# One-hots of sources on GpSimd instead of VectorE in the build of a count matrix (graph network, one Trainium2 core)

### What does this kernel compute?

```python
def layer0(x, src, dst, W, b):
    src, dst = with_self_loops(src, dst)
    norm = dinv[src] * dinv[dst]
    xw = x @ W
    return relu(segment_sum(xw[src] * norm[:, None], dst) + b)
...
def layer3(x, W1, b1, W2, b2, edge_index):
    dst, nbr = edge_index[0], edge_index[1]
    agg = segment_sum(x[nbr], dst, num_segments=n)
    cnt = segment_sum(ones, dst, num_segments=n)
    return x @ W1.T + b1 + (agg / maximum(cnt, 1)[:, None]) @ W2.T + b2
```

### Which lines change?

GpSimd makes the source one-hots, one operation for each work item in place of one for eight, and signals each finished group of eight as VectorE did. It waits for the same counts of `built`. VectorE's loop keeps the cell one-hots alone, so it no longer waits for a place in the ring of source one-hots. Rings, sizes, types and the order of TensorE's and ScalarE's work stay.

```diff
@@ GpSimd, behind the gathers of the edge rows
             pool.wait_ge(meta_ready, 1)
 
+            def make_low_hot(g):
+
+                for j in range(GRP):
+                    ins = pool.tensor_scalar(at_place[:, g % 4, j, :], iota_b, columns[:, 0, g * GRP + j:g * GRP + j + 1],
+                                             None, ALU.is_equal)
+                ins.then_inc(low_hot, 1)
+
+            pool.wait_ge(built, 1)
+            for g in range(NI // GRP):
+                if g >= 4:
+                    pool.wait_ge(built, (g - 3) * GRP + 1)
+                make_low_hot(g)
+
             pool.sem_inc(kept, 2)
@@ VectorE
-            def make_low_hot(g):
-
-                shape3 = [P, GRP, P]
-                v.tensor_tensor(at_place[:, g % 4, :, :], iota_b.unsqueeze(1).to_broadcast(shape3),
-                                columns[:, 0, g * GRP:(g + 1) * GRP].unsqueeze(2).to_broadcast(shape3),
-                                ALU.is_equal).then_inc(low_hot, 1)
-
             v.wait_ge(built, 1)
-            for g in range(NI // GRP):
-                if g >= 4:
-                    v.wait_ge(built, (g - 3) * GRP + 1)
-                make_low_hot(g)
-                for i in range(g * GRP, (g + 1) * GRP):
-                    if i >= 4:
-                        v.wait_ge(built, i - 2)
-                    v.tensor_scalar(cells[:, i % 4, :], cell_row, columns[:, 1, i:i + 1], None,
-                                    ALU.is_equal).then_inc(cell_hot, 1)
+            for i in range(NI):
+                if i >= 4:
+                    v.wait_ge(built, i - 2)
+                v.tensor_scalar(cells[:, i % 4, :], cell_row, columns[:, 1, i:i + 1], None,
+                                ALU.is_equal).then_inc(cell_hot, 1)
```

### What does the profiler show before the change?

The page is one execution under the profiler, slowest core; times in us unless marked ns, Lnnn a source line. Parts: engine busy times, 40 slices in busy tenths (PEclk is TensorE's granted clock), DMA queues, the critical chain, the costliest instruction groups (busy, mean ns, idle before and its releaser), DMA issues.

```text
span 2145.9 us, 27983 instructions
## 1 busy us (share of the span) xinstructions
PE 1594.8 (74%) x6952; PEld 1160.2 (54%) x6952; DVE 1224.4 (57%) x3066; ACT 886.1 (41%) x2889; POOL 534.3 (25%) x582
## 2 busy tenths in 40 slices
PE   5845566569999999976787778787730703899998
PEld 3632222227878787844555556555510502788887
DVE  7567787883111111126999999999977704422222
ACT  1223565652323232310777667775747703500000
POOL 0010000000000000007777777777401363100000
PEclk8656776779999999986999998999875856999999
DMA  4001332324767676637777777777630120144442
GB/s 156 0 20 62 127 153 123 153 93 148 223 200 225 201 220 206 215 97 252 242 242 240 238 238 232 238 241 239 204 126 0 61 50 21 62 163 166 166 166 75
DMA packets 177707, 337.13 MB, mean 157 GB/s; under 512 B 19089, under 2 KB 122907, under 8 KB 168219
## 3 DMA queue, kind: packets, MB, share of 16 engines
q1 hardware_dynamic: 141867, 222.07, 30.8%
q0 software_dynamic: 35712, 113.55, 17.5%
HBM read 236.31 MB, written 99.66 MB: 157 GB/s over the span
## 4 chain that ended last, share of the span: by engine, by line
PE 51%; DVE 24%; issue 14%; ACT 5%; DVEq 2%; DMA 2%; POOL 1%; ACTq 1%; SPq 0%; POOLq 0%
PE ps L1130 13%; PE ps L1021 12%; DVE maskT L1378 5%; PE ps L1058 5%; DVE acc L1541 4%; PE ps L1069 3%; DVE mask L1366 3%; PE ps L1005 3%; PE ps L975 3%; PE ps L992 2%; PE ps L996 2%; PE ps L889 1%; ACT arena L806 1%; DVE pairs L1517 1%; POOL arena L643 1%
## 5 line engine op out<-in xcount | busy, mean ns | idle before, releaser
L643 POOL DMA_INDIRECT arena<-vq_table,srcT x416 | 421.6, 1014 | 169.1 <-issue 99.4
L806 ACT ACTIVATE arena<-arena 128x64 f32<-128x64 f32 x1664 | 398.5, 334 | 0.4
L1058 PE MATMUL ps<-aux,maskT 128*128 x832 | 252.4, 433 | 57.6 <-DVE maskT L1496 49.7
L1069 PE MATMUL ps<-arena,mask 128*128 128x260 f32 x832 | 254.2, 420 | 30.9 <-DVE acc L1541 20.3
L1021 PE MATMUL ps<-acc,arena 128*128 128x256 f32 x1150 | 274.2, 379 | 0.0
L1130 PE MATMUL ps<-acc,arena 128*128 128x257 f32 x1250 | 271.1, 380 | 0.5 <-DVEq L1749 0.5
L975 PE MATMUL ps<-maskT,mask 128*128 128x400 bf16 x600 | 177.7, 437 | 117.6 <-DVE maskT L1378 84.0
L1130 PEld LDWEIGHTS ps<-acc,arena 128*128 128x128 f32 x1250 | 237.4, 190 | 34.2 <-DVEq L1749 0.9
L1058 PEld LDWEIGHTS ps<-aux,maskT 128*128 128x128 f32 x832 | 169.0, 214 | 121.1 <-issue 97.7
L1021 PEld LDWEIGHTS ps<-acc,arena 128*128 128x128 f32 x1150 | 209.6, 190 | 44.7 <-issue 22.5
L766 ACT COPY mask<-ps 128x512 f32<-128x512 f32 (+1 forms) x175 | 94.0, 540 | 326.6 <-PE ps L1005 305.5
(11 more groups left out here) (327 smaller groups left out, 2027.4 us busy)
## 6 DMA issues: line engine op xcount, KB each, us to landing
arena<-counts SPq DMA_DIRECT2D x25, 1600.0 KB, 6.7
counts<-mask SPq DMA_DIRECT2D x150, 256.0 KB, 2.9
counts_t<-aux SPq DMA_DIRECT2D x23, 1600.0 KB, 5.2
arena<-counts_t SPq DMA_DIRECT2D x23, 1600.0 KB, 7.6
pairs<-dst_rows SPq DMA_DIRECT2D x104, 256.0 KB, 4.8
vq_table<-arena SPq DMA_DIRECT2D x26, 256.0 KB, 2.0
arena<-vq_table,srcT POOLq DMA_INDIRECT x416, 4.3
l_table<-acc SPq DMA_DIRECT2D x13, 264.0 KB, 2.2
```

Of the source, the lines that this page charges most:

```text
L643: pool.indirect_dma_start(out=slots[:, i % SLOTS, :], out_offset=None, in_=vq_table, in_offset=bass.IndirectOffsetOnAxis(ap=srcT[:, i:i + ...
L806: ins = nc.scalar.mul(rows, rows, slots[:, i % SLOTS, D + h:D + h + 1])
L1058: mm = pe.matmul(ps[:, q % 3, n * D:(n + 1) * D], maskT[:, s % 2 * QUAD + q % 2 * 2 + n, :], aux[:, bass.ds(tiles[q % 4 * 2 + n], 1), :].r ...
L1069: pe.matmul(ps[:, 3 + i % 3, 0:D + H], mask[:, i // GRP % 2, i % GRP, :], slots[:, i % SLOTS, 0:D + H], start=True, stop=True).then_inc(v_ ...
```

### How fast was the old version?

| | |
|---|---|
| measured time, median of three | 2147.63 us |
| the profiled execution's own time | 2147.66 us |
| its span | 2145.9 us |
| busy: PE / DVE / ACT / POOL | 1594.8 / 1224.4 / 886.1 / 534.3 us |
| the build of the counts | about 187 to 481 us of the span |

### What did the forecast say?

VectorE was taken to bound the build of 294 us; with GpSimd taking turns, 0.327 + 0.25 = 0.577 us an item makes the stage 346 us, the change +52 us: 2200 us, range 2080 to 2250.

### What happened to the run time?

Run time went up by 3.0%.

The changed kernel takes 2212.29 us (median of four, 2209.61 to 2213.35) against 2147.13 us before on the same chip: 1.0301 times the time, 95% interval 1.0283 to 1.0319. It is 65 us slower. The profiled execution of the kernel after has a span of 2210.2 us, 64.3 us more than before.

What follows compares the result with a forecast made beforehand.

Steps and rivals of the forecast that it cites:

- GpSimd would keep up by itself, 0.25 us an operation: Count matrix build: 600 GpSimd operations of 128x128, priced from its initialisations at 0.25 us an item, 150 us in all.
- they take turns: Build: VectorE's cell one-hot and GpSimd's operation exclude each other; 0.577 us an item, stage 346 us, change +52 us.
- VectorE bounds the stage, and the 91 us alone would win up to 96 us: Build: VectorE's one-hots total 254 us; without 91.3 us of source one-hots the stage needs about 198 us.
- little of the 53 us of waiting is left to be won: Build: VectorE's 53 us of waiting for TensorE follow the 1.2 us source one-hot; with turn-taking little is left to win.
- the change added no work behind it: After the count matrix build: nothing changes behind the stage.

### Why the prediction had the time and missed several of its steps

**The main cause.** GpSimd needs about 0.60 us for each 128x128 source one-hot, and there are 600: 361 us, in a stage that took 294 us. It was busy without a break, VectorE stood idle for 172 us, and the build ended 69 us later; the kernel went from 2147.1 to 2212.3 us. With VectorE's cell one-hots left out from the fifth on, GpSimd still took 0.58 us for each and the kernel 2197.4 us. So GpSimd's own speed is the cause; working beside VectorE adds 15 us.

**Forecast 2200 us, slower, range 2080 to 2250.** The time came out at 2212 us. The sum behind it was 0.327 us for a cell one-hot plus 0.25 us for a source one-hot, in turns, 0.577 us an item. Measured was 0.601 us an item, but it is a single term, GpSimd's own. That a sum of two wrong terms came within 0.024 us of it is luck.

**The step "GpSimd would keep up by itself, 0.25 us an operation" was wrong by more than a factor of two.** It was taken from initialisations (an iota of 128 elements in 0.23 us, a select in 0.28 us), and the real operation reads a tensor, takes a scalar from memory and compares. Without VectorE's one-hots beside it the operation takes 0.58 us. With one operation of 1024 elements in place of eight of 128 it took 2.97 us, so 2.6 ns an element and 0.26 us for the instruction: the initialisations come near the second part and show nothing of the first. The Trainium skill, GPSIMD Engine Reference, section 4.1, has GpSimd at "roughly line-rate" for one input; these 2.6 ns an element disagree, since VectorE passed 1024 elements with two inputs in 1.218 us, 1.2 ns an element with its fixed cost, and the measurement decides.

**The step "they take turns" was right in kind and far too large in size.** In the changed kernel VectorE's cell one-hot took 0.354 us on average in place of 0.319 us, and GpSimd's operation 0.60 us in place of the 0.58 us that it needs without them. With the source one-hots shared out group by group, full turns would have given some 2270 us, and the kernel took 2144.8 us. Beside GpSimd operations of 2.97 us single cell one-hots took up to 1.196 us. 73 of the 85 that took over 0.5 us ended 0.12 us after an operation of GpSimd's, while 149 of under 0.4 us lay wholly inside one. The Trainium skill, SBUF — State Buffer, "Who interferes with whom", says that of GpSimd and VectorE in a 2-port mode the second to issue is blocked for the whole instruction of the first. No run shows whether the cell one-hot is in such a mode; what it shows is a block, but one that lasted 1.2 us at most beside operations of 3 us.

**The step "VectorE bounds the stage, and the 91 us alone would win up to 96 us" was wrong, and this did not show in the time.** With the source one-hots left out on both engines after the first four groups the kernel took 2140.1 us, 7 us less than before. The sum of busy times, 162.7 + 91.3 = 254 us, counts overlap twice: with the waits of 53.2 us beside it, it is more than the 294 us of the stage. Records of neighbouring cell one-hots overlap, four of 0.32 us that wait for nothing take 1.02 us, and the time in which VectorE was busy at all is 240.8 us. Its own work in a group of eight items is 1.13 us for the source one-hots and 8 x 0.23 us for the cells, 3.0 us of 3.92 us.

What sets the pace is a chain between two engines: source one-hots 1.13 us, TensorE's start behind them 0.90 us, its first product, and the four cell one-hots that the ring of four had no place for, each behind a product. With TensorE at its lower clock the last two are 0.53 and 1.3 us and the group takes 3.9 us, at its upper clock 3.4 us. Groups in which TensorE's load of eight bank numbers took over 1.4 us in place of 0.59 us, 23 of the 75, take 4.5 us. The usual load was hidden under the source one-hots. Take these away, and the load comes to light in their place. ScalarE's copying and clearing then hold 31% of the chain in place of 12%, and what they alone would allow was not tried.

Two runs show the chain. With the load moved behind the wait for the source one-hots, nothing else changed, the kernel before grew by 44 us, 0.58 us a group. With the source one-hots left out and the load in the middle of the group before, the kernel fell from 2140.1 to 2082.3 us. Of that gain 34 us were made in the 23 groups of the long loads and 16 us in groups in which TensorE's first product had run at the lower clock; the granted clock of the build rose from 0.71 to 0.90 of 2.4 GHz. Where neither applied, the load of 0.59 us was worth 0.17 us a group.

**The step "little of the 53 us of waiting is left to be won" pointed at that chain without reading it.** The waits of VectorE for TensorE came 75 times in 75 groups, always behind the source one-hot, and were put down to TensorE running dry for lack of one-hots. The rows of one group of the kernel before say more: the first cell one-hot was done 0.24 us after the source one-hot, and the first product began 0.90 us after it, because TensorE's sequencer was still at its load of the window number (0.30 us) and the arithmetic behind it.

**What was counted right:** GpSimd had nothing else to do in the stage; the change added no work behind it, and the difference of the spans, 64.3 us, was made in the build, less 5 us that other stages gave back.

### What carries over to other kernels?

Price an operation that moves to GpSimd by an operation of the same kind and inputs, not by an initialisation; if the trace has none, run one, and ask first whether count x price fits into the stage (600 x 0.60 us did not fit into 294 us). Before work is taken off the busiest engine, read one round of its loop in the chain of waits and in the sequencers' rows: a sum of busy times near the period does not prove a bound when the engine also waits once a round. Take an engine's pace from the starts of operations that wait for nothing (0.23 us here), not from the mean length of their records (0.32 us). And compare many rounds before the sum of one is taken for the stage: here the rounds took 3.4, 3.9 and 4.5 us. Leaving the work out gives the most that any such move can win in one run; here it was 7 us, and a register load moved to another place in the program was worth 58 us once the work was gone, most of it because the load had been three times as long in every third group.

### What did the runs show of the hardware?

A load of registers by a sequencer is not short, and some of these loads, near large transfers, took three times as long as the rest. TensorE's load of eight numbers took 0.59 us as a rule and one number 0.30 us. In the kernel before 23 of the 75 loads of eight took 1.4 to 1.8 us, and there are 23 stores of a 1600 KB strip in the build; in the run without source one-hots each of the 23 long ones began 1.6 to 3.1 us after a strip's store was issued, while a store takes 5.2 us to land. One such pair there (the load, then the store; ns, and the start):

```profile
L984 PEldq TENSOR_LOAD <-pairs x1: 1774/1774/1774, 218.4 to 218.4; - x1
```

```profile
L475 SPq DMA_DIRECT2D counts_t<-aux x1: 320/320/320, 216.6 to 216.6; - x1
...
DMA to landing us min/median/max: 5.2/5.2/5.2
```

That the store causes it was not tried; a kernel with smaller stores was not run. But with the load moved behind the wait no load began between 0.4 and 3.7 us after a store's issue, and none took over 0.98 us. ScalarE's longest load of one number took 0.89 us, the usual one 0.28 us.

VectorE's record of an operation can be longer than its share of the engine's time: cell one-hots with records of 0.32 us started every 0.23 us where they waited for nothing.

Of two equal register loads the first was gone from the compiled program, right before the second as well as with a wait between them: an experiment that doubles a cost should show the doubled count in its trace before its time is read.
